# A fused decoder layer: the core's own two token tiles first through load, norm and projections, and the order of the low parts and roots around them

### Which function is being tuned?

```python
x = x + attn(layernorm(x), Wq, Wk, Wv, Wo)
x = x + xattn(layernorm(x), ctx_1024, Wq_x, bq_x, Wk_x, bk_x)
x = x + ffn(layernorm(x), gate_codes, gate_scales, up_codes, up_scales, down_codes, down_scales)

def layernorm(x): return (x - mean(x)) / sqrt(var(x) + 1e-5)
def attn(x, Wq, Wk, Wv, Wo):
    q, k, v = heads(x @ Wq), heads(x @ Wk), heads(x @ Wv)     # 16 heads of 128
    q, k = rope(q), rope(k)
    p = softmax(where(causal, q @ k.T / sqrt(128), -1e30))
    return unheads(p @ v) @ Wo
```

### Which lines change?

SyncE loads the core's own two tiles, the weights of head 0 and the value weights of group 0, and only then the other two tiles. VectorE does moments, mean and centring for the own tiles alone, and later for the others. Its roots are made for two tiles at a time; of the own tiles the seed and the first two steps stand ahead of the low parts of x, the last step behind those of the first weights. TensorE transposes two tiles, runs 18 more matmuls of the identity, then makes the query and the keys of the own tokens of head 0, the values of tile 0, and only then transposes the other two tiles; the keys of the other tokens come after the values of tile 1 and the rows of roots. The high and low parts of head 0's query weights are split from those of its key weights. The warm-up has 12 matmuls in place of 24. The order of ScalarE's copies follows.

```diff
--- before.py
+++ after.py
@@ -47,7 +47,8 @@
 NEG = -1e30
 ABOVE_ALL = 3e38
 SCALE = 1.0 / float(np.sqrt(HD))
-WARM_UP = 24
+WARM_UP = 12
+FIRST_WAIT = 18
 NORM_WAIT = 14
 
 
@@ -235,6 +236,7 @@
         s_xn, s_xt, s_xt_hi, s_xt_lo = sem("s_xn"), sem("s_xt"), sem("s_xt_hi"), sem("s_xt_lo")
         s_cp, s_cq, s_ce, s_cmax, s_cexp = sem("s_cp"), sem("s_cq"), sem("s_ce"), sem("s_cmax"), sem("s_cexp")
         s_cinv, s_cnorm, s_ct, s_ca = sem("s_cinv"), sem("s_cnorm"), sem("s_ct"), sem("s_ca")
+        s_first_hi, s_first_lo = sem("s_first_query_hi"), sem("s_first_query_lo")
         s_wqk_hi, s_wqk_lo, s_wo_hi, s_wo_lo = sem("s_wqk_hi"), sem("s_wqk_lo"), sem("s_wo_hi"), sem("s_wo_lo")
         s_wv_hi, s_wv_lo = sem("s_wv_hi"), sem("s_wv_lo")
 
@@ -289,6 +291,8 @@
 
                 if u < H:
                     needs(sp, s_wqk_lo, u - 1)
+                    if u == 2:
+                        sp.wait_ge(s_first_lo, 1)
                     sp.dma_start(wqk_raw[:, u % 2, :, :], wqk_in[u]).then_inc(s_wqk[u % 2], 16)
                 if u >= 2:
                     needs(sp, s_wo_lo, u - 3)
@@ -315,11 +319,16 @@
                     sp.dma_start(xw[:, c, :, :], xw_in[:, c, :, :]).then_inc(s_cin[c], 16)
                 sp.dma_start(xb[:, :], xb_in).then_inc(s_xb, 16)
 
-            for t in range(TT):
+            def tokens(t):
                 sp.dma_start(token_tile(t), x_dram[:, t, :]).then_inc(s_x[t], 16)
+
+            tokens(0)
+            tokens(1)
             head_weights(0)
             for c in range(KC):
                 value_weights(0, c)
+            tokens(2)
+            tokens(3)
             sp.dma_start(rope_t[:, :, :], rope_in).then_inc(s_rope, 16)
             head_weights(1)
             sp.dma_start(mask[:, :], mask_in).then_inc(s_mask, 16)
@@ -415,20 +424,41 @@
                 last.then_inc(s_xt, 1)
 
             def values(g, t):
-                pe.wait_ge(s_wv_lo, KC * (g + 1))
                 pe.wait_ge(s_xt_lo, t + 1 if g == 0 else TT)
                 if g > 0:
+                    pe.wait_ge(s_wv_lo, KC * (g + 1))
                     pe.wait_ge(s_vc, TT * g + t)
                     needs(pe, s_vl, splits_before(g, t))
                 rows = slice(t * P, (t + 1) * P)
                 for c in range(KC):
+                    if g == t == 0:
+                        pe.wait_ge(s_wv_lo, c + 1)
                     last = product(bank[values_bank(g, t)][:, :], xT_hi[:, c, rows], xT_lo[:, c, rows],
                                    wv_hi[:, g % 2, c, :], wv_lo[:, g % 2, c, :], c == 0, c == KC - 1)
                 last.then_inc(s_v, 1)
 
+            def first_query():
+                pe.wait_ge(s_first_lo, 1)
+                pe.wait_ge(s_xt_lo, QT)
+                for c in range(KC):
+                    cols = slice(c * HD, (c + 1) * HD)
+                    last = product(bank[Q_BANK][:, 0:Q], wh_hi[:, 0, 0, cols], wh_lo[:, 0, 0, cols],
+                                   xT_hi[:, c, 0:Q], xT_lo[:, c, 0:Q], c == 0, c == KC - 1)
+                last.then_inc(s_proj[0], 1)
+
+            def first_keys(others):
+                pe.wait_ge(s_wqk_lo, 1)
+                pe.wait_ge(s_xt_lo, (QT, TT)[others])
+                tokens = slice(Q, S) if others else slice(0, Q)
+                for c in range(KC):
+                    cols = slice(c * HD, (c + 1) * HD)
+                    last = product(bank[K_BANK][:, tokens], wh_hi[:, 0, 1, cols], wh_lo[:, 0, 1, cols],
+                                   xT_hi[:, c, tokens], xT_lo[:, c, tokens], c == 0, c == KC - 1)
+                if others:
+                    last.then_inc(s_proj[1], 1)
+
             def project(u, qk):
                 pe.wait_ge(s_wqk_lo, u + 1)
-                pe.wait_ge(s_xt_lo, (QT, TT)[qk])
                 needs(pe, s_qk_lo[qk], u)
                 n = (Q, S)[qk]
                 dst = bank[(Q_BANK, K_BANK)[qk]][:, 0:n]
@@ -543,14 +573,19 @@
 
             pe.wait_ge(s_const, 2)
             keep_clock(WARM_UP, SA_BANK)
-            for n in range(TT):
-                transpose_x(n)
-            project(0, 0)
-            project(0, 1)
+            transpose_x(0)
+            transpose_x(1)
+            keep_clock(FIRST_WAIT, O_BANK + 1)
+            first_query()
+            first_keys(False)
             values(0, 0)
+            transpose_x(2)
+            transpose_x(3)
+            values(0, 1)
             rows_of_roots()
-            for t in range(1, TT):
-                values(0, t)
+            first_keys(True)
+            values(0, 2)
+            values(0, 3)
 
             for s in range(H - 1):
                 scores(s)
@@ -700,7 +735,7 @@
 
             def copy_values(g, t):
                 act.wait_ge(s_v, TT * g + t + 1)
-                act.wait_ge(s_root, 1)
+                act.wait_ge(s_root, 1 if g == 0 and t < QT else 2)
                 needs(act, s_pv, G * (g - 1))
                 split = t in SPLIT_TILES and g < SPLIT_GROUPS
                 act.activation((v_hi if split else v)[:, g % 2, t, :], bank[values_bank(g, t)][:, :], ACT.Copy,
@@ -754,18 +789,22 @@
 
             hi_of_x(0)
             hi_of_x(1)
-            hi_of_query_key_weights(0)
+            act.wait_ge(s_wqk[0], 16)
+            copy(wh_hi[:, 0, 0, :], wqk_raw[:, 0, 0, :], s_first_hi)
+            copy(wh_hi[:, 0, 1, :], wqk_raw[:, 0, 1, :], s_wqk_hi)
+            for c in range(KC):
+                hi_of_value_weights(0, c)
+            copy_values(0, 0)
             hi_of_x(2)
             hi_of_x(3)
-            for c in range(KC):
-                hi_of_value_weights(0, c)
             hi_of_query_key_weights(1)
-            copy_values(0, 0)
-            for c in range(KC):
-                hi_of_value_weights(1, c)
+            hi_of_value_weights(1, 0)
+            hi_of_value_weights(1, 1)
             copy_values(0, 1)
             hi_of_qk(0, 0)
             hi_of_qk(0, 1)
+            hi_of_value_weights(1, 2)
+            hi_of_value_weights(1, 3)
             copy_values(0, 2)
             copy_values(0, 3)
 
@@ -865,24 +904,33 @@
                     last = dve.bn_aggr(ln_mv[:, t, :], ln_stats[:, t, 0:parts, :].rearrange("p a s -> p (a s)"))
                 in_turn(last)
 
-            def norm_root(tiles, done=None):
+            def root_seed(tiles):
 
                 n = slice(tiles[0], tiles[-1] + 1)
                 var, root = ln_var[:, n], ln_rstd[:, n]
                 in_turn(dve.tensor_scalar(var, ln_mv[:, n, 1], EPS, None, ALU.add))
                 in_turn(dve.tensor_scalar(root.bitcast(I32), var.bitcast(I32), -0.5, RSQRT_SEED, ALU.mult, ALU.add))
-                for factor in NEWTON[:-1]:
-                    for t in tiles:
-                        one = slice(t, t + 1)
-                        last = dve.scalar_tensor_tensor(out=ln_tmp[:, one], in0=ln_rstd[:, one], scalar=ln_var[:, one],
-                                                        in1=ln_rstd[:, one], op0=ALU.mult, op1=ALU.mult)
+
+            def newton(tiles, factor, done=None):
+                n = slice(tiles[0], tiles[-1] + 1)
+                root = ln_rstd[:, n]
+                for t in tiles:
+                    one = slice(t, t + 1)
+                    last = dve.scalar_tensor_tensor(out=ln_tmp[:, one], in0=ln_rstd[:, one], scalar=ln_var[:, one],
+                                                    in1=ln_rstd[:, one], op0=ALU.mult, op1=ALU.mult)
+                in_turn(last)
+                last = dve.scalar_tensor_tensor(out=root, in0=ln_tmp[:, n], scalar=-3.0 * factor * factor, in1=root,
+                                                op0=ALU.add, op1=ALU.mult)
+                if done is None:
                     in_turn(last)
-                    last = dve.scalar_tensor_tensor(out=root, in0=ln_tmp[:, n], scalar=-3.0 * factor * factor, in1=root,
-                                                    op0=ALU.add, op1=ALU.mult)
-                    if done is None or factor != NEWTON[-2]:
-                        in_turn(last)
-                    else:
-                        last.then_inc(done, 1)
+                else:
+                    last.then_inc(done, 1)
+
+            def norm_root(tiles, done=None):
+                root_seed(tiles)
+                for factor in NEWTON[:-2]:
+                    newton(tiles, factor)
+                newton(tiles, NEWTON[-2], done)
 
             def apply_norm(n, t):
                 needs(dve, s_xt, n - 1)
@@ -899,10 +947,10 @@
             def subtract_mean(t):
                 dve.tensor_scalar(centred(t), token_tile(t), ln_mv[:, t, 0:1], None, ALU.subtract).then_inc(s_xn, 1)
 
-            def lo_of_query_key_weights(u):
-                dve.wait_ge(s_wqk_hi, u + 1)
-                dve.tensor_tensor(wh_lo[:, u % 2, 0:2, :], wqk_raw[:, u % 2, :, :], wh_hi[:, u % 2, 0:2, :].bitcast(F32),
-                                  ALU.subtract).then_inc(s_wqk_lo, 1)
+            def lo_of_first_weights(qk, hi_done, done):
```

(51 more changed lines are left out.)

### Where does the old version spend its time?

One profiled execution on the slowest core, in us unless ns is written; L12 is line 12 of the kernel. 1 busy time (PEld: TensorE's weight loads), 2 busy tenths in 40 slices (PEclk: granted clock), 3 DMA queues, 4 the chain that ended last, 5 costly groups with the idle time before them and its releaser, 6 DMA issues.

```text
span 367.1 us, 5997 instructions; the slowest of 8 cores (365.3 to 367.1 us)
## 1 busy us (share of the span) xinstructions
PE 351.8 (96%) x2154; PEld 309.8 (84%) x2154; DVE 312.8 (85%) x634; ACT 197.1 (54%) x345; POOL 79.2 (22%) x53
## 2 busy tenths in 40 slices
PE   7799899999999999999999888999999999999996
PEld 7678788888888888887777677989999999999994
DVE  3968978878888778789587898999999999999953
ACT  1646567665676655675776622655554444455520
POOL 0061555334554323331562200000000000000000
PEclk9899999999999999999999999999999999999999
DMA  7798323555441263312110000100001110000001
GB/s 192 252 263 200 112 87 102 85 137 127 129 132 60 100 191 111 93 56 71 50 58 0 3 0 2 59 29 30 29 30 36 45 36 30 29 30 0 2 0 57
DMA packets 13852, 28.03 MB, mean 76 GB/s; under 512 B 1664, under 2 KB 4480, under 8 KB 13824
## 3 DMA queue, kind: packets, MB, share of 16 engines
q1 hardware_dynamic: 13824, 27.66, 26.3%
HBM read 27.13 MB, written 0.52 MB: 75 GB/s over the span
## 4 chain that ended last, share of the span: by engine, by line
PE 83%; DVE 10%; ACT 2%; issue 2%; DMA 2%; SPq 0%; DVEq 0%; ACTq 0%
PE bank L399 24%; PE bank L401 23%; PE bank L400 23%; PE bank L458 2%; PE bank L501 2%; DMA x_others<-x_in 2%; PE bank L482 2%; PE bank L485 2%; PE bank L483 2%; DVE w_f L1010 1%; DVE w_lo L1016 1%; DVE ln_stats L859 1%; PE bank L516 1%; PE bank L496 1%; PE bank L506 1%
## 5 line engine op out<-in xcount | busy, mean ns | idle before, releaser
L399 PE MATMUL bank<-xT,w_hi 128*128 128x256 f32 x252 | 70.8, 281 | 0.0
L401 PE MATMUL bank<-xT,w_lo 128*128 128x256 f32 x252 | 70.8, 281 | 0.0
L400 PE MATMUL bank<-xT,w_hi 128*128 128x256 f32 x252 | 70.7, 281 | 0.0
L675 ACT ACTIVATE w_hi<-w_f 128x1024 fp32r<-128x1024 f32 x48 | 50.5, 1056 | 28.6 <-DVE w_f L1010 27.6
L365 POOL TENSOR_TENSOR wh_lo<-wqk_raw,wh_hi 128x1024 fp32r<-128x1024 f32 x15 | 36.1, 2403 | 113.4 <-ACT wh_hi L675 93.8
L1016 DVE TENSOR_TENSOR w_lo<-w_f,w_hi 128x1024 fp32r<-128x1024 f32 x45 | 53.6, 1217 | 0.3 <-ACT w_hi L675 0.3
L400 PEld LDWEIGHTS bank<-xT,w_hi 128*128 128x128 f32 x252 | 47.5, 188 | 0.5
L399 PEld LDWEIGHTS bank<-xT,w_hi 128*128 128x128 f32 x252 | 47.4, 188 | 0.5
L401 PEld LDWEIGHTS bank<-xT,w_lo 128*128 128x128 f32 x252 | 47.5, 188 | 0.0
L399 PE MATMUL bank<-xT,wh_hi 128*128 128x256 f32 (+1 forms) x128 | 44.1, 344 | 2.1 <-DVE wh_lo L904 2.1
L401 PE MATMUL bank<-xT,wh_lo 128*128 128x256 f32 (+1 forms) x128 | 43.9, 343 | 0.0
(11 more groups left out here) (129 smaller groups left out, 807.3 us busy)
## 6 DMA issues: line engine op xcount, KB each, us to landing
wqk_raw<-wqk_in SPq DMA_DIRECT2D x16, 512.0 KB, 3.3
wv_raw<-wv_in SPq DMA_DIRECT2D x16, 256.0 KB, 7.0
wo_raw<-wo_in SPq DMA_DIRECT2D x16, 256.0 KB, 4.2
scales_gu<-scales_gu_in SPq DMA_DIRECT2D x16, 256.0 KB, 3.2
packed<-codes_in SPq DMA_DIRECT2D x16, 192.0 KB, 5.1
x<-x_in SPq DMA_DIRECT2D x2, 256.0 KB, 2.8
x_others<-x_in SPq DMA_DIRECT2D x2, 256.0 KB, 5.6
rope_t<-rope_in SPq DMA_DIRECT2D x1, 512.0 KB, 11.1
```

Source lines behind the costliest of these rows:

```text
L399: pe.matmul(dst, hi, rhi, start=first, stop=False)
L400: pe.matmul(dst, hi, rlo, start=False, stop=False)
L401: return pe.matmul(dst, lo, rhi, start=False, stop=last)
L675: act.activation(dst, src, ACT.Copy).then_inc(done, 1)
```

### How long did it take before?

| | us |
|---|---|
| measured, median of 3 (lowest to highest) | 386.5 (369.51 to 387.08) |
| the profiled execution's own time | 369.62 |
| its span, slowest core (all cores) | 367.1 (365.3 to 367.1) |
| TensorE busy | 351.8 (96%) |
| VectorE busy | 312.8 (85%) |
| ScalarE busy | 197.1 (54%) |
| GpSimd busy | 79.2 (22%) |

### Faster or slower?

Faster: a run takes 0.7% less time than it did.

| | before | changed |
|---|---|---|
| measured, lower level, us | 369.51 and 369.54 | 366.53 to 367.63, median 367.06 |
| profiled execution, us | 369.62 | 366.53 |
| its slowest core's span, us | 367.1 | 364.0 |

The ratio is 0.993, 95% interval 0.9917 to 0.9943: about 2.5 us faster, a small gain clear of the noise. The two higher times of the table before, and single executions in the experiments, belong to an upper level at which the cores of one die show a lower granted clock (0.92, say, in place of 1.00); unless it is said otherwise, all times from here on are of the lower level, from which the forecast was made too. The medians differ by 2.5 us and the two profiled executions by 3.1 us, as the profiled one is the fastest of the changed kernel's four.

A forecast was written before the change was run, and what follows sets the result against it. TensorE, practically never idle from the first projection, was taken as the bound. An earlier start and perhaps a held clock, less transposes and a wait, gave 2 to 3.5 us at the scores; 3 us off 369.6 gives 366.6 us, range 363.8 to 369.4.

The forecast's parts named there:

- the first projection near 10.5 us: Start of TensorE's first query of head 0, after its weights land at about 8.2 to 9 us; 3.5 us sooner.
- 2 to 3.5 us at the scores and 366.6 us in all: Scores of head 0 start 2 to 3.5 us sooner; later stages hand most on, 3 us off 369.6 us.
- 3.5 us for the start: Ahead of head 0: the first query starts 3.5 us sooner, without the wait for the other two tiles.
- 1.7 us for the clock: Between first projection and scores: about 1.7 us of 17.9 us is due to 3.4 us at granted clock 0.51.
- 1 us for transposes: Given back: transposes of the other tiles, about 1 us, now lie inside TensorE's stream before the scores.
- 0.7 us of idle time ahead of the other tiles' transposes: TensorE perhaps idles 0.7 us, as the other tiles' moments stand behind all low parts of the value weights.
- The clock: left open in the forecast: Scores of head 0 start near 28.5 us if the clock holds, near 30 us if gaps cost it again.
- VectorE's chain as the second limit: Rope tables to low keys, 6.6 us; with rows of roots 1.5 to 2 us sooner, ends near 28.3 us.
- The order of the loads: Ahead of head 0: its weights take the other tiles' place in the queue, arriving about 8.2 to 9 us.

### Why the forecast came near although a step of it failed

**The main cause.** The kernel is bound by TensorE, which is busy without a gap from the first projection of head 0 to the scores of head 0 (17.90 us busy of 17.90 before, 17.27 of 17.27 after), so the time is set by when that stream starts and how long it takes. On the slowest cores the first projection moved from 13.96 to 11.45 us (2.51 us sooner), since it no longer waits for moments, centring and transposes of the other two token tiles. The stream from there to the scores went from 17.90 to 17.27 us. Holding the clock took 1.21 us off it: the kernel before, with 8 matmuls of the identity put into its idle stretch of 2.07 us and nothing else changed, took 16.69 us from projection to scores, and its own cores 4 and 6, which had kept the clock anyway, took 16.68 us. The new order put 0.58 us back: the other tiles' transposes take 0.79 us inside the stream (17.16 to 17.95 us), and some 0.2 us of waiting for the diagonals of roots fell away. 2.51 + 1.21 − 0.58 = 3.14 us at the scores, 3.1 us in the span of the profiled executions, 2.5 us (0.7%) in the median time. The held clock alone, tried in the kernel before, gave a ratio of 0.9972; the whole change gave 0.993. That the start of the stream sets the time was tried by itself: with 11 matmuls of the identity ahead of the projection in place of 18, the stream started 1.4 us sooner, the scores 1.2 us sooner, and the kernel took 1.2 us less.

**The step that failed: the first projection near 10.5 us.** The forecast let the arrival of head 0's weights decide, at 8.2 to 9 us. ScalarE took them up at 8.24 us without waiting, and the low part of the query weights was done at about 9.86 us. What held the projection until 11.45 us was the change's own 18 matmuls of the identity, 4.18 us from 7.51 us on, a term that the sum put at nothing though it stands in the diff. With 11 of them the projection started at 10.03 us, the scores at 27.50 us, and the kernel took 365.88 us (ratio to before 0.989). The 12 warm-up matmuls cost something as well: on core 0 they held the first transposes, and the 18 matmuls behind these, until 6.63 us, 0.6 us after the first tile was centred; what fewer of them would give was not tried.

**The sum, 2 to 3.5 us at the scores and 366.6 us in all: near, and in part by luck.** It came to 3.14 us and 367.06 us. The gain in the time was put at 3 us and measured as 2.5 us. But the terms were 3.5 us for the start, 1.7 us for the clock, less 1 us for transposes and less 0.7 us for a wait, 3.5 us in all; the runs have 2.51 us, 1.21 us, less 0.58 us net, and no wait. Each term was off, and the errors cancelled but for some 0.4 us.

**0.7 us of idle time ahead of the other tiles' transposes: did not come.** VectorE had the first of these tiles centred at about 15.9 us, and TensorE came to it only at 17.16 us. The later start of the stream had swallowed the wait. With 11 fillers it showed: 0.94 us on one core. So this miss made up for most of the late projection, and the scores came at 28.72 us, where 28.5 us was forecast.

**The clock: left open in the forecast, held in fact on all eight cores.** What it was worth was mis-sized, at 1.7 us, half of the 3.4 us at a granted clock of 0.51. The runs have 1.21 us. Matmuls of 512 columns start 0.43 us apart at the lower level and 0.23 us apart at the upper, so the 3.4 us lose about 1.5 us; and a stream that is on time has to wait some 0.2 us for VectorE's diagonals of roots. The fillers are what held the clock. With none, TensorE was idle for 2.25 or 2.27 us ahead of the projection on five cores, these ran some 3.4 us at 0.51 of the clock (the lower level, 1.2 GHz) soon behind it, and the kernel took 366.79 us, the same as with 18 within the noise, though the projection of core 0 started at 10.49 in place of 11.45 us. The Trainium skill, page "TensorE: Matmul & The Clock Gate", section "What's actually happening", says that the array's clock has two states, 1.2 GHz when idle or cold and 2.4 GHz when busy. This case's trace agrees on the levels: the granted clock is 0.51 or 1.00, with the 0.43 and 0.23 us given above. It also agrees that idle time can lead to the lower one, but it did not on every core: three of eight kept the clock across 2.06 or 2.07 us in the kernel before.

**VectorE's chain as the second limit, 6.6 us long and ending near 28.3 us: right.** It took 6.56 us and ended at 28.52 us, 0.2 us ahead of the scores. It did so because the rows of roots, at which it begins, start at 20.84 us in place of 22.61 us. With the rows put behind the keys of the other tokens, 1.4 us later in the stream, TensorE was idle for 1.18 us ahead of the scores, and the stream from projection to scores took 18.62 us in place of 17.26 us (core 4, granted clock 1.00).

**The order of the loads: taken for the bound, and it is needed, but elsewhere.** With the four token tiles loaded first and all else as changed, the kernel took 368.71 us, ratio 0.9975 in place of 0.993. The first query was not what suffered, since the fillers covered its later weights. It was the value weights, whose last part was taken up 2.5 us later on the slowest core, and through VectorE the other tiles, whose transposes TensorE then had to wait for (1.04 us).

**Not separated.** The place of the roots among VectorE's low parts, the order of ScalarE's copies and the halved warm-up were not tried alone. TensorE has no wait on core 0 of the changed kernel that would point to the first two.

### What carries over to other kernels?

Where one engine is busy almost without a gap to the end, a change at the head is worth the difference between the old and the new start of the gapless stream, plus what the stream itself gains or loses; write both terms down, and read the second from a window between the same two instructions. Price a stretch at the lower clock by how far apart the matmuls start at both levels (0.43 and 0.23 us here), and not by the ratio of the clocks. Filler matmuls that hold the clock are work in order like any other: count them until their end, and compare that with when the first real operand is ready (9.86 us against 11.45 us here). When a head start is bought, look for the second chain that ends just ahead of the same point (0.2 us here), and move its first link too.

### What did the runs show of the hardware that was not expected?

- The same idle time does not always cost the clock. In the kernel before, all eight cores were idle for 2.06 or 2.07 us ahead of the projection; five lost the clock, three kept it. In the changed kernel without fillers, five cores with 2.25 or 2.27 us of idle time lost it, while three with 2.55, 2.59 and 2.88 us kept it. The length of the idle time alone doesn't tell; what does was not tried. Nor does the clock fall with the idle time itself: on core 1 of the kernel before TensorE ran at the upper level for 1.2 us from the projection on (13.96 to 15.12 us), and only then 3.4 us at the lower.
- Loads put ahead in the one queue pushed all that stood behind them, not only the next. With 0.5 MB of tokens ahead of 0.5 MB of head weights and 1 MB of value weights, ScalarE took up the first at 9.52 us in place of 7.64 us and the last part of the second at 15.26 us in place of 12.74 us, on the core that was then the slowest.
- The 512-column matmuls of this kernel (fp32r, all eight cores at work) start 0.43 us apart at a granted clock of 0.51 and 0.23 us apart at 1.00: the upper level is worth a factor of 1.8 and not of 2.
